# A two-layer macaron transformer on eight cores: GpSimd splits the weights in pieces of 256 columns and begins at the second layer norm, and the output weights are loaded ahead of the wait for the slopes

## The chip, the cores and the metric

The kernel runs on 8 cores of one Trainium2 chip. Each core has five engines with queues of their own: TensorE (PE in the profile), VectorE (DVE), ScalarE (ACT), GpSimd (POOL) and SyncE (SP), which here only issues transfers. They are ordered by semaphores alone. The metric is the device time of the slowest core, in microseconds; lower is better.

## The reference

The input is 4 sequences of 512 tokens by 512 numbers, all float32. `_layernorm` subtracts the mean and divides by the deviation. Six residual steps follow each other:

```python
x = x + 0.5 * _L0_ffn_ref(_layernorm(x), L0_ffn_route_w, L0_ffn_A, L0_ffn_Bw)
x = x + _L0_attn_ref(_layernorm(x), L0_attn_Wq, L0_attn_Wkv, L0_attn_Wo)
x = x + 0.5 * _L0_ffn_ref(_layernorm(x), L0_ffn_route_w, L0_ffn_A, L0_ffn_Bw)
x = x + 0.5 * _L1_ffn_ref(_layernorm(x), L1_ffn_W_base, L1_ffn_b_base, ..., L1_ffn_active)
x = x + _L1_attn_ref(_layernorm(x), L1_attn_w_qkv, L1_attn_b_qkv, L1_attn_w_out, L1_attn_b_out)
x = x + 0.5 * _L1_ffn_ref(_layernorm(x), L1_ffn_W_base, L1_ffn_b_base, ..., L1_ffn_active)
```

- `_L0_ffn_ref`: the best of 8 experts by a routing product, whose low-rank product (rank 16) is weighted by the logit.
- `_L0_attn_ref`: 32 heads of 16 with one shared key and value (`Wkv` is 512 x 32), a slope times the distance as bias, causal softmax, output product with `Wo`.
- `_L1_ffn_ref`: a full 512 x 512 product and four active low-rank experts of 16, mixed by a softmax. Which four is read from `active`.
- `_L1_attn_ref`: 32 heads with keys and values of their own, biases and slopes, causal softmax, output product.

## The kernel before

Two cores share a sequence. Up to the second attention's keys both compute the whole sequence of 512 tokens in four tiles of 128; from there each takes its own 256 queries. The steps run in an order written out by hand (`START_ORDER`, `MIDDLE_ORDER`, `LAST_ORDER`), tiles in two groups of two, and every engine walks the same list of steps.

**Split weights.** Products that need float32 accuracy are made of three fast ones (`thrice`): a matrix is split into a high part, which is the float32 value rounded to the type fp32r, and a low part, which is the rest. The high part is a cast, the low part a subtraction of two SBUF tensors. ScalarE and VectorE split the first weights (`w_kv0`, `w_q0`). GpSimd splits all later ones: the first attention's output weights `w_o0` (L1284, L1286), and then ten halves of 128x1024 each (`HALVES`; `load_half` L1224, `split_half` L1238 and L1240): `w_q1`, `w_v1`, `w_o1`, `w_k1` and `w_base`. For each half GpSimd waits for its load into `staged`, casts it, waits for the cast, subtracts, waits for that, and issues the load of the next half. The halves of `w_q1` and `w_o1` go back to DRAM (`cut_dram`). The last two, of `w_base`, are written where the first attention's query weights lie, so they wait for its projections.

**When GpSimd starts.** After small work at the start (masks, the key parts, the slopes' parts at L1267 to L1277) its queue waits for the fifth projection of the first attention to be cut (`lo_done`, L1281). It then loads the first half and splits `w_o0`.

**SP's queue.** It issues the loads of x and the first weights, then those of the small tensors down to `pos_col` (L1389), and then waits for the key parts (L1391), stores them three times, waits for the slopes, stores these to DRAM, waits for that store, loads them back (L1317), and then issues the loads of `w_o0`'s raw form `o0` and of three biases (L1399 to L1402). Then come the stacks of queries for the attention.

**From 18 to 62 us.** VectorE finishes the first feed-forward step and the attention's layer norm `p_` (nine tiny instructions for each tile and then `xhat`, L949). The second pair of tiles is normalised last. Behind that, VectorE's queue holds `picks()` (L1155 to L1173): sixteen small instructions, each waiting for the one before, that build the selection of the active experts. Behind them stands `act_low` (L958) of the second pair of tiles, and TensorE's `project_group` of these tiles waits for it. Five projections of queries and keys follow. Each is cut into three bfloat16 parts by ScalarE and VectorE (`high`, `middle`, `low`; VectorE at L1041, L1043, L1046) and moved into place by DMA.

**The first attention, 62 to 185 us.** Eight units of four heads. For each, TensorE computes scores for the row maxima (L548, L550), VectorE reduces them out of PSUM (L1057) and cuts the maxima into three parts in four small instructions (`split_max`, L1068 to L1074), TensorE turns them (L560), ScalarE copies them (L835), SP moves them into the query stack (L1323), and only then are the final scores made (L585), exponentiated (L843) and multiplied with the values (L601). After each second unit one chunk is normalised in three VectorE instructions (L1091, L1098, L1100).

Of the kernel before, what the change touches and what calls it, by code (L numbers as in the profile page):

```python
# [22 lines left out]
F32 = mybir.dt.float32  # L23
# [3 lines left out]
ALU = mybir.AluOpType  # L27
# [4 lines left out]
P = 128  # L32
BATCH, SEQ, D = 4, 512, 512
SHARERS = CORES // BATCH
KC = D // P
QT = SEQ // P
# [97 lines left out]
def macaron(nc, w, out):  # L134
# [20 lines left out]
    with ctx:  # L155
# [14 lines left out]
        b_qk1 = sb("b_qk1", [P, 2 * CHUNKS])  # L170
        b_o1 = sb("b_o1", [P, D])
# [223 lines left out]
        with nc.Block() as block:  # L395
# [820 lines left out]
            def _(pool):  # L1216
# [6 lines left out]
                def load_half(i):  # L1223
                    pool.dma_start(staged[:], w[HALVES[i][0]].rearrange("(c p) m -> p c m", p=P)[:, :, half_cols(i)]).then_inc(got_staged, 16)  # L1224

                def split_half(i):
# [10 lines left out]
                    pool.wait_ge(got_staged, (i + 1) * 16)  # L1237
                    pool.tensor_copy(h, staged[:]).then_inc(split1, 1)  # L1238
                    pool.wait_ge(split1, 2 * i + 1)
                    pool.tensor_tensor(l, staged[:], h.bitcast(F32), ALU.subtract).then_inc(split1, 1)  # L1240
                    pool.wait_ge(split1, 2 * i + 2)
# [38 lines left out]

                pool.wait_ge(AT["m_"]["lo_done"], len(HEAD0))  # L1281
                load_half(0)
                pool.wait_ge(got_raw0[2], 16)
                pool.tensor_copy(w_o0[0][:], o0[:]).then_inc(high0, 1)  # L1284
                pool.wait_ge(high0, 3)
                pool.tensor_tensor(w_o0[1][:], o0[:], w_o0[0][:].bitcast(F32), ALU.subtract).then_inc(low0, 1)  # L1286
                pool.wait_ge(low0, 3)
# [14 lines left out]
            def _(sp):  # L1302
                def chunks(name):
                    return w[name].rearrange("(c p) m -> p c m", p=P)
# [83 lines left out]
                sp.dma_start(pos_row[:], w["pos_row"].partition_broadcast(P)).then_inc(got_pos, 16)  # L1388
                sp.dma_start(pos_col[:], w["pos_col"]).then_inc(got_pos, 16)  # L1389

                sp.wait_ge(key_cut, 3)  # L1391
# [6 lines left out]
                load_slopes(ATT0)  # L1398
                sp.dma_start(o0[:], chunks("wo0")).then_inc(got_raw0[2], 16)  # L1399
                sp.dma_start(b_qk1[:], w["bqk1"]).then_inc(got_bias, 16)  # L1400
                sp.dma_start(b_v1[:], w["bv1"]).then_inc(got_bias, 16)
                sp.dma_start(b_o1[:], w["bo1"].partition_broadcast(P)).then_inc(got_bias, 16)  # L1402
                s = AT["m_"]
# [100 lines left out]
```

## Time and profile before

| | us |
|---|---|
| median of 3 runs | 375.39 (370.51 to 377.54) |
| profiled execution | 373.05 |
| its span, slowest core (core 7) | 371.2 |
| spans of the eight cores | 354.6 to 371.2 |
| mean granted TensorE clock, core 7 | 0.829 |

| engine | busy us | share of the span |
|---|---|---|
| TensorE | 317.6 | 86% |
| VectorE | 224.4 | 60% |
| ScalarE | 126.0 | 34% |
| GpSimd | 79.9 | 22% |

By the page's chain of the work that ended last, TensorE holds 64% of the span and VectorE 22%. In a row of the profile, the line number is that of the program before, the engine is PE, DVE, ACT, POOL or SPq (SP's queue), and the tiles are written as output<-inputs. The clock is told as a share of full speed, 2.4 GHz.

### The profile page before, as it was taken

The numbers are of one execution on the slowest core, as the hardware profiler recorded it, in microseconds if no ns is written. First come the engines' busy times: TensorE is split into PE (matmuls) and PEld (weight loads), VectorE is DVE, ScalarE is ACT, GpSimd is POOL, SyncE is SP. The second block draws the span as 40 slices with busy tenths as digits, with TensorE's granted clock in tenths as the row PEclk, the third lists the DMA queues.
The fourth block names the chain that finished last, engine by engine and source line by source line (L and its number), as shares of the span: only waits on it lengthen the run. The fifth ranks groups of instructions, "written<-read, shape, count | busy, mean of one in ns | idle before, by whom it ended". The sixth has DMA issues, their size and how long they took to land.

```text
span 371.2 us, 5288 instructions; the slowest of 8 cores (354.6 to 371.2 us)
## 1 busy us (share of the span) xinstructions
PE 317.6 (86%) x1912; PEld 186.3 (50%) x1912; DVE 224.4 (60%) x631; ACT 126.0 (34%) x220; POOL 79.9 (22%) x98
## 2 busy tenths in 40 slices
PE   1956997979999799799978999999839897979596
PEld 1736972333343143134655686789525454545374
DVE  4899438755776866610998626614766685731832
ACT  1251472325554254351011110225474343541010
POOL 1320000973656544300010000003522220000000
PEclk9988667668888678778879896999988998978669
DMA  7633041144655262000081001101621542200001
GB/s 187 192 67 112 21 139 64 59 173 119 205 164 197 70 230 90 20 28 2 0 241 12 3 0 28 30 0 51 206 64 45 152 147 75 82 23 3 0 0 57
DMA packets 22402, 31.15 MB, mean 84 GB/s; under 512 B 6175, under 2 KB 14396, under 8 KB 22115
## 3 DMA queue, kind: packets, MB, share of 16 engines
q1 hardware_dynamic: 18249, 18.23, 17.2%
q0 software_dynamic: 4128, 12.59, 10.3%
q8 instruction: 15, 0.25, 0.3%
q14 instruction: 10, 0.08, 0.1%
HBM read 15.74 MB, written 4.99 MB: 56 GB/s over the span
## 4 chain that ended last, share of the span: by engine, by line
PE 64%; DVE 22%; ACT 4%; issue 4%; DMA 3%; SPq 2%; ACTq 0%; DVEq 0%
PE Y L401 15%; PE S L401 8%; DVE neg_max L1057 8%; PE Y L601 7%; PE Y L548 6%; PE S L585 5%; PE Y L427 4%; PE Y L550 3%; PE S L419 3%; PE S L577 2%; PE S L588 2%; PE Y L471 2%; PE S L610 2%; DMA Qs<-nm_rows 2%; PE Y L448 2%
## 5 line engine op out<-in xcount | busy, mean ns | idle before, releaser
L1057 DVE TENSOR_REDUCE neg_max<-Y 128x1 f32<-128x512 f32 (+3 forms) x136 | 81.1, 653 | 42.0 <-PE Y L550 41.6
L843 ACT ACTIVATE probs<-S 128x1024 f32<-128x1024 f32 (+1 forms) x80 | 62.0, 806 | 35.1 <-PE S L585 14.2
L601 PE MATMUL Y<-probs,vv 128*32 128x128 f32 (+5 forms) x512 | 45.3, 435 | 1.2 <-ACT probs L843 0.9
L387 POOL DMA_DIRECT2D Ks<-k_parts x32 | 16.3, 516 | 96.7 <-DVE k_parts L1046 75.0
L548 PE MATMUL Y<-k_all,Qs 102*128 102x128 bf16 (+3 forms) x128 | 34.5, 354 | 2.9 <-DVE neg_max L1057 2.6
L585 PE MATMUL S<-Qs,k_all 105*128 105x512 bf16 x80 | 33.9, 460 | 0.8 <-ACT probs L843 0.7
L427 PE MATMUL Y<-ident,xhat 128*128 128x128 f32 x88 | 15.7, 333 | 16.5 <-DVE xhat L949 16.5
L548 PE MATMUL Y<-Ks,Qs 102*128 102x256 bf16 (+1 forms) x64 | 19.0, 346 | 7.1 <-DVE neg_max L1057 5.7
L550 PE MATMUL Y<-causal,identb 128*128 128x128 bf16 (+2 forms) x88 | 24.8, 282 | 0.0
L548 PEld LDWEIGHTS Y<-k_all,Qs 102*128 102x128 bf16 x128 | 13.1, 113 | 22.0 <-DVE neg_max L1057 10.1
L585 PEld LDWEIGHTS S<-Qs,k_all 105*128 105x128 bf16 x80 | 8.6, 108 | 29.0 <-issue 14.4
L427 PEld LDWEIGHTS Y<-ident,xhat 128*128 128x128 f32 x88 | 12.8, 172 | 19.7 <-DVE xhat L949 10.8
L577 PE MATMUL S<-Qs,Ks 105*128 105x256 bf16 (+3 forms) x128 | 17.1, 259 | 4.3 <-DMA Qs<-nm_rows 4.3
L601 PEld LDWEIGHTS Y<-probs,vv 128*32 128x32 f32 x512 | 10.7, 114 | 19.8 <-ACT probs L843 11.3
L1111 DVE RECIPROCAL den<-S 128x128 f32<-128x128 f32 x6 | 5.7, 954 | 21.6 <-PE S L610 21.6
L835 ACT CAST nm_rows<-Y 48x128 bf16<-48x128 f32 (+1 forms) x16 | 4.1, 256 | 42.3 <-PE Y L560 42.3
L857 ACT COPY o_raw<-Y 128x512 f32<-128x512 f32 (+1 forms) x16 | 7.7, 479 | 31.4 <-PE Y L601 31.4
L958 DVE TENSOR_TENSOR act_low<-Y,act_high 128x512 fp32r<-128x512 f32 x14 | 9.1, 686 | 14.9 <-ACT act_high L752 14.8
L752 ACT CAST act_high<-Y 128x512 fp32r<-128x512 f32 x14 | 7.8, 590 | 23.8 <-PE Y L427 23.7
L550 PE MATMUL Y<-causal_own,identb 128*128 128x256 bf16 (+1 forms) x48 | 15.5, 323 | 0.0
L588 PE MATMUL S<-causal_t,identb 128*128 128x512 bf16 x32 | 15.1, 473 | 0.0
L752 ACT COPY xT<-Y 128x512 f32<-128x512 f32 x8 | 4.5, 587 | 31.3 <-PE Y L427 31.3
(231 smaller groups left out, 674.2 us busy)
## 6 DMA issues: line engine op xcount, KB each, us to landing
Qs<-q_parts SPq DMA_DIRECT2D x32, 96.0 KB, 2.1
Ks<-k_parts POOLq DMA_DIRECT2D x32, 96.0 KB, 2.2
Qs<-q_parts SPq DMA_DIRECT2D x32, 48.0 KB, 1.9
x<-in_x SPq DMA_DIRECT2D x4, 256.0 KB, 5.2
w_q<-in_wq SPq DMA_DIRECT2D x1, 1024.0 KB, 10.5
w_o<-in_wo SPq DMA_DIRECT2D x1, 1024.0 KB, 7.1
staged<-in_w_q POOLq DMA_DIRECT2D x2, 512.0 KB, 5.0
staged<-in_w_v POOLq DMA_DIRECT2D x2, 512.0 KB, 4.8
```

The costliest lines, as they stand in the source:

```text
L387: eng.dma_start(stack[0:SLOPE0, n % STACKS, j, :], slots[(n % 2) * UH + j::CH]).then_inc(out_sem, 16)
L401: last = pe.matmul(dst, a, b, start=start and i == 0, stop=stop and i == len(factors) - 1)
L427: last = pe.transpose(Y[t][:, k * P:(k + 1) * P], xhat[:, t, k * P:(k + 1) * P], ident[:])
L548: pe.matmul(view[:, i, :], queries(at, n)[0:MAX0, j, tile_of(qt)], keys(at, n, j, MAX0, slice(0, wide)), start=i == 0, stop=False)
L550: pe.matmul(view[:, :, wide - masked:wide], identb[:], mask[:].unsqueeze(1).broadcast_to([P, len(heads), masked]), start=False, stop=True) ...
L577: pe.matmul(bank[:, b, :], keys(at, n, j, USED, tile_of(kt)), queries(at, n)[:, j, kt * at.width:at.queries], start=b == 0, stop=False)
L585: last = pe.matmul(bank, keys(at, n, 0, USED, tile_of(kt)), queries(at, n)[:, :, tile_of(qt)], start=True, stop=qt != kt)
L588: last = pe.matmul(bank, identb[:], causal_t[:].unsqueeze(1).broadcast_to([P, UH, P]), start=False, stop=True)
L601: last = pe.matmul(pO[32 * j:32 * (j + 1), kt * at.width:at.queries], v, probs_for(at, kt, j), start=kt == 0, stop=kt == QT - 1)
L752: act.copy((xT if tag in ("a_", "b_") else act_high)[:, :, tile_of(t)], Y[t][:].rearrange("p (k q) -> p k q", k=KC)).then_inc(s["xt_high"], 1)
L843: act.activation(probs_of(at, kt, members), scores_view(at, i), ACT.Exp, scale=SCORE_SCALE).then_inc(s["exp_done"], 1)
L1057: dve.tensor_reduce(neg_max[:, qt, heads[0]:heads[0] + m], turning[at.at[item] % 3][:, 0:m * wide].rearrange("p (h k) -> p h k", h=m), AX. ...
```

## The change

Three edits, all in the part of GpSimd and in SP's queue.

- The splits are made in pieces. A cast of 128x1024 or 128x2048 becomes four, one for each block of 128 rows of the weight; they have 256 columns for a half and 512 for `w_o0`. The subtractions have 256 columns each, four for a half and eight for `w_o0`. Only the last piece counts up the semaphore, so the pieces follow each other with no wait.
- GpSimd no longer waits for the fifth projection before it splits. The load of the first half is issued as soon as its small work is done, and the split of `w_o0` waits for the attention's four normalised tiles (`xhat` of `p_`) instead.
- SP issues the loads of `o0` and of the three biases right after `pos_col`, ahead of the wait for the key parts.

```diff
--- before.py
+++ after.py
@@ -1235,9 +1235,13 @@
                     if name == "w_base":
                         pool.wait_ge(AT["m_"]["proj"], len(HEAD0))
                     pool.wait_ge(got_staged, (i + 1) * 16)
-                    pool.tensor_copy(h, staged[:]).then_inc(split1, 1)
+                    for k in range(KC):
+                        last = pool.tensor_copy(h[:, k], staged[:, k])
+                    last.then_inc(split1, 1)
                     pool.wait_ge(split1, 2 * i + 1)
-                    pool.tensor_tensor(l, staged[:], h.bitcast(F32), ALU.subtract).then_inc(split1, 1)
+                    for k in range(KC):
+                        last = pool.tensor_tensor(l[:, k], staged[:, k], h[:, k].bitcast(F32), ALU.subtract)
+                    last.then_inc(split1, 1)
                     pool.wait_ge(split1, 2 * i + 2)
                     if i + 1 < len(HALVES):
                         load_half(i + 1)
@@ -1278,12 +1282,17 @@
                                  slope_parts[:].unsqueeze(1).unsqueeze(3).broadcast_to([HEADS, TERMS // PARTS, PARTS, SEQ])
                                  ).then_inc(slope_wide, 1)
 
-                pool.wait_ge(AT["m_"]["lo_done"], len(HEAD0))
                 load_half(0)
+                pool.wait_ge(F["p_"]["xhat"], QT)
                 pool.wait_ge(got_raw0[2], 16)
-                pool.tensor_copy(w_o0[0][:], o0[:]).then_inc(high0, 1)
+                for k in range(KC):
+                    last = pool.tensor_copy(w_o0[0][:, k], o0[:, k])
+                last.then_inc(high0, 1)
                 pool.wait_ge(high0, 3)
-                pool.tensor_tensor(w_o0[1][:], o0[:], w_o0[0][:].bitcast(F32), ALU.subtract).then_inc(low0, 1)
+                for k in range(KC):
+                    for half in (slice(0, D // 2), slice(D // 2, D)):
+                        last = pool.tensor_tensor(w_o0[1][:, k, half], o0[:, k, half], w_o0[0][:, k, half].bitcast(F32), ALU.subtract)
+                last.then_inc(low0, 1)
                 pool.wait_ge(low0, 3)
                 for i in range(len(HALVES)):
                     split_half(i)
@@ -1387,6 +1396,10 @@
                 sp.dma_start(w_b1[Z1:Z1 + 1, :], w["b_base"].rearrange("(a d) -> a d", a=1)).then_inc(got_raw1, 16)
                 sp.dma_start(pos_row[:], w["pos_row"].partition_broadcast(P)).then_inc(got_pos, 16)
                 sp.dma_start(pos_col[:], w["pos_col"]).then_inc(got_pos, 16)
+                sp.dma_start(o0[:], chunks("wo0")).then_inc(got_raw0[2], 16)
+                sp.dma_start(b_qk1[:], w["bqk1"]).then_inc(got_bias, 16)
+                sp.dma_start(b_v1[:], w["bv1"]).then_inc(got_bias, 16)
+                sp.dma_start(b_o1[:], w["bo1"].partition_broadcast(P)).then_inc(got_bias, 16)
 
                 sp.wait_ge(key_cut, 3)
                 for k in range(3):
@@ -1396,10 +1409,6 @@
                 sp.dma_start(slope_dram.rearrange("k h t -> h k t"), slope_rows[:]).then_inc(got_rows, 16)
                 sp.wait_ge(got_rows, 16)
                 load_slopes(ATT0)
-                sp.dma_start(o0[:], chunks("wo0")).then_inc(got_raw0[2], 16)
-                sp.dma_start(b_qk1[:], w["bqk1"]).then_inc(got_bias, 16)
-                sp.dma_start(b_v1[:], w["bv1"]).then_inc(got_bias, 16)
-                sp.dma_start(b_o1[:], w["bo1"].partition_broadcast(P)).then_inc(got_bias, 16)
                 s = AT["m_"]
                 load_stack(ATT0, 0)
                 terms_done(sp, ATT0, HEAD0.index(("K", 0)))
```

## Rows read from the trace of the kernel before

**Rows 1.** Busy time by stretch, core 7: length, busy us (instructions) by engine, clock, DMA
```profile
73.30:88.02 14.72, 12.45 (x78) 4.68 (x74) 9.57 (x15) 5.92 (x8) 9.36 (x8) 0.74 0.45 142
88.02:99.16 11.14, 11.14 (x78) 4.35 (x74) 7.16 (x15) 5.92 (x8) 5.64 (x5) 0.81 0.42 129
99.16:111.11 11.95, 11.22 (x78) 4.34 (x74) 8.28 (x17) 5.92 (x8) 7.50 (x5) 0.81 0.66 213
111.11:125.06 13.95, 11.66 (x78) 4.13 (x74) 10.97 (x18) 5.92 (x8) 7.50 (x8) 0.80 0.52 173
125.06:139.40 14.34, 13.31 (x78) 4.72 (x74) 9.50 (x17) 5.92 (x8) 8.79 (x8) 0.68 0.50 161
139.40:151.06 11.66, 11.56 (x78) 4.12 (x74) 8.69 (x19) 5.92 (x8) 4.81 (x4) 0.81 0.22 79
```

**Rows 2.** Timeline, VectorE, core 7: start, us, line, operation, shapes, count [idle]
```profile
73.92 0.17 DVE L1070 TENSOR_TENSOR nm_rest<-neg_max,nm_parts 128x16 f32<-128x16 f32 x1
...
74.12 2.21 DVE L1072 CAST nm_parts<-nm_rest 128x16 bf16<-128x16 f32 x1
...
99.82 1.06 DVE L1074 TENSOR_TENSOR nm_parts<-nm_rest,nm_parts 128x16 bf16<-128x16 f32 x1
...
117.55 2.66 DVE L1091 TENSOR_TENSOR oT<-oT,den 128x512 f32<-128x512 f32 x1
...
125.29 2.27 DVE L1070 TENSOR_TENSOR nm_rest<-neg_max,nm_parts 128x16 f32<-128x16 f32 x1
...
151.72 2.21 DVE L1072 CAST nm_parts<-nm_rest 128x16 bf16<-128x16 f32 x1
```

**Rows 3.** Timeline of GpSimd, core 7
```profile
66.23 1.91 POOL L1284 CAST w_o_high<-w_o 128x2048 fp32r<-128x2048 f32 x1
...
68.23 4.51 POOL L1286 TENSOR_TENSOR w_o_low<-w_o,w_o_high 128x2048 fp32r<-128x2048 f32 x1
...
73.92 2.37 POOL L1240 TENSOR_TENSOR cut_low<-staged,cut_high 128x1024 fp32r<-128x1024 f32 x1
...
151.52 2.37 POOL L1240 TENSOR_TENSOR w_base_low<-staged,w_base_high 128x1024 fp32r<-128x1024 f32 x1
```

**Rows 4.** Timeline of TensorE, core 7, the second projection group
```profile
37.20 0.55 PE L401 MATMUL S<-act_high,w_q_high 128*128 128x256 f32 x1 [3.20 <-issue]
```

**Rows 5.** Timeline of VectorE, core 7, 32 to 53 us
```profile
32.03 0.48 DVE L1155 MEMSET wzT<- 1x512 f32 x1 [0.16 <-issue]
...
35.50 0.28 DVE L1173 TENSOR_SCALAR bias_bc<-ones,rb 16x128 f32<-16x128 f32 x1
...
35.81 1.29 DVE L958 TENSOR_TENSOR act_low<-Y,act_high 128x512 fp32r<-128x512 f32 x2
...
52.23 0.69 DVE L1046 TENSOR_TENSOR q_parts<-rest,q_parts 128x512 bf16<-128x512 f32 x1 [2.36 <-ACT q_parts L811]
```

**Rows 6.** Timeline of core 0, 13 to 21 us, VectorE and GpSimd
```profile
13.65 0.47 DVE L977 TENSOR_SCALAR gate<-number,pick,mx 128x8 f32<-128x8 f32 x2
...
16.42 1.14 POOL L1263 TENSOR_TENSOR key_parts<-key_rows,key_parts 1x512 bf16<-1x512 f32 x1
...
16.70 1.38 DVE L977 TENSOR_SCALAR gate<-number,pick,mx 128x8 f32<-128x8 f32 x2
...
19.28 2.74 POOL L1277 COPY slope_rows<-slope_parts 32x3072 bf16<-32x3072 bf16 x1
...
20.93 0.27 DVE L939 TENSOR_SCALAR ln_ve<-ln_mean_var 128x1 f32<-128x1 f32 x2
```

**Rows 7.** Waits and timeline of SP's queue, core 7
```profile
SPq L1393 <- POOL key_parts L1264: 4.0, 1, 4.0
...
23.78 0.40 SPq L1399 DMA_DIRECT2D w_o<-in_wo  x1
...
25.23 1.34 SPq L1402 DMA_DIRECT2D b_o<-in_bo  x1
```

**Rows 8.** The page's DMA issues: KB each, us to landing
```profile
Qs<-q_parts SPq DMA_DIRECT2D x32, 96.0 KB, 2.1
```

## The prediction

> **What bounds the kernel now.** I read the cores' spans first, then the page's chain, then the two stretches that the change touches: the first attention, where GpSimd splits weights now, and the projections ahead of it, where it will. No row of the page looks alarming about GpSimd. It is busy for 22% of the span and nearly nothing on the page's chain of work is its own. What it costs shows in VectorE's rows instead. The busy time by unit of the attention [rows 1] is one row for each of the units of four heads, cut where VectorE begins to split the maxima. The quick ones take 11.14 us (11.66 with one chunk normalised in them), the others 11.95, 13.95, 14.34 and 14.72. VectorE's timeline [rows 2] says why: the small instructions of the split have 128x16 elements and need some 0.17 us (the one at 73.92), yet L1072 took 2.21 at 74.12 and at 151.72, L1070 took 2.27 at 125.29, L1074 1.06 at 99.82, and L1091 2.66 where its shape needs 0.69 (the last line of [rows 5]). GpSimd's timeline [rows 3] has the other half: its subtraction ran from 73.92 to 76.29, and the VectorE instruction that began at 74.12 ended at 76.33, just behind it. The instruction at 73.92, which began together with it, was not held. So a VectorE instruction that needs what GpSimd holds waits for the end of the GpSimd instruction. Reductions out of PSUM go on unharmed all the while.
>
> This is on the path. TensorE can't turn the maxima, ScalarE can't copy them and SP can't send them before the split is done, and a unit cannot begin without them. What each hold costs, unit against unit [rows 1]: 14.72 - 11.14 = 3.6, 11.95 - 11.14 = 0.8, 13.95 - 11.66 = 2.3, 14.34 - 11.14 = 3.2. The long holds of the split cost more than their own length (3.6 + 3.2 = 6.8 for 2.0 + 2.1, a factor of 1.65), and these two rows also show the lowest granted clocks, 0.74 and 0.68 against 0.81. The hold at 151.72 falls in the unit cut off here; by that factor it cost 3.3. Together 13.2 us of the 371.2 are lost to GpSimd's splits. That is the most the change can win on this core.
>
> **The change part by part.** *Start and pieces.* The new wait stands at the head of everything that GpSimd has left to do; only the first half's load is now issued ahead of it. GpSimd waits for four normalised tiles instead of the fifth projection. The last of them is written just before VectorE's memset at 32.03 [rows 5], so the output weights are split from 32.0, not 66.23 [rows 3]. A piece: the subtraction takes 4.51 us for 2048 columns and 2.37 for 1024 [rows 3], that is 2.1 ns a column and some 0.2 fixed, so 256 columns take 0.6 to 0.75; a cast of 512 columns takes 0.5 (1.91 / 4). Four casts and eight subtractions: 6.4 us with none of the fixed part paid again, 8 with all of it. GpSimd's own length costs nothing: the last base weights were ready at 153.9 [rows 3] and the step that wants them comes only after this attention.
>
> *What stands there.* This is the price. From 32.03 to 35.78 VectorE runs sixteen tiny dependent instructions (the first and the last of them in [rows 5]), the choice of the active experts, each waiting for the one before. Behind them in its queue stands act_low at 35.81, and TensorE's second projection group waits for that: it sat idle 3.20 us and began at 37.20 [rows 4]. Nothing covers this; each microsecond on the sixteen is a microsecond on the path. Are they of a form that is held? A tensor_scalar of 128x8, two of which need 0.47 on the undisturbed cores, took 1.38 for two on core 0 beside a GpSimd subtraction that ended at 17.56; two of 128x1 took 0.27 in the middle of a GpSimd copy [rows 6]. So the one-element ones (four) and the memset go free, and eleven are exposed: casts and tensor_scalars of 2 to 128 columns and three two-input instructions, like those of [rows 2]. Twelve GpSimd pieces lie from 32.0 on. If one exposed instruction slips in at each boundary, as the one at 73.92 did [rows 2], the eleven need eleven pieces of some 0.6 plus their own length: about 7.7 us from 32.7 to 40.3, where they needed 3.1. That is 4.5 us lost. Bounds: if several slip in at each boundary, 0.5; if GpSimd lets none in within its two runs, they come after 38.6 to 40 and the loss is 6. I take 4.5, since the one boundary that the rows show passed one instruction.
>
> The Trainium skill (SBUF — State Buffer, Who interferes with whom) says that VectorE and GpSimd share one pair of ports as an exclusive lock held for the whole instruction, and that casts, copies and tensor_scalars in a two-port mode and two-input instructions contend while reductions don't. The trace agrees with it, by the 2.21 us and the unharmed reductions; by this rule the pieces shorten each hold and also multiply the occasions for one, which is the sum made above.
>
> *The projections, 37 to 62.* GpSimd's splits of the first halves lie here, 40 us and on. Seven exposed VectorE instructions stand here, each held for at most 0.7. Before the last, VectorE idled 2.36 us [rows 5], there are shorter gaps ahead of it, and TensorE runs its projections without waiting for them. I cost this at nothing; without that cover it would be up to 2.
>
> *The attention afterwards.* Nine periods of the splitting take from 73.92 to 151.52, 8.6 us each [rows 3]; six more instructions in each make it some 9.2, of which 4.0 are splitting. Begun at 40.1, the tenth half ends at about 40 + 4 + 9 x 9.2 = 127, so the last quarter of the attention is nearly free. Seven places remain that can be hit: six splits of the maxima and a chunk normalised. GpSimd is busy 4.0 of 9.2 us and a place is some 0.9 long, so about half are hit, 3.5. A hit costs from half a piece, 0.3, to one piece for each of its four instructions, 2.4; I take 1.1, as a hit can begin anywhere in a run and the run ends. With a factor of 1.45, between the plain price of the short hold and 1.65, this is 5.6 us, bounds 1 and 12.
>
> *The moved transfers.* Four issues took 2.8 us of SP's time, from 23.78 to 26.57 [rows 7]. They pass SP's waits for the keys, for the slopes and for the slopes' round trip, and now stand ahead of the first, where SP waited 4.0 us anyway: nothing. A megabyte now runs from about 13 to 21 us beside the tail of the first loads; what it delays, the slopes' round trip, is wanted only at 55. The first half's load likewise moves to 21. Both at nothing, at most 0.5.
>
> **Sum.** -13.2 + 5.6 + 4.5 = -3.1 us. The profiled execution took 373.05 (span 371.2 and 1.85 around it); it comes to 370.0. It lay 2.3 under the median of the runs shown, 375.39, so the predicted median is 372.3, told as 372. The sum is that of the slowest core, and I take the same core to stay the slowest.
>
> **Rivals.**
> 1. *The holds vanish.* If several VectorE instructions pass at each boundary, the choice of experts loses 0.5 and the attention keeps 1: -13.2 + 1.5 = -11.7. A middle of this case, -9.5, gives 366. For it: pieces a quarter as long, and the instruction that passed at 73.92. Against it: at that boundary GpSimd was waiting for a semaphore of its own, which its pieces no longer do.
> 2. *The lock passes from piece to piece (the other side).* GpSimd's next piece is queued already, VectorE's next instruction waits for a semaphore first. Then a run of pieces holds like the long instruction did: a mean rest of 1.9 us, times 3.5 hits, times 1.65, is 11; the choice of experts loses 6. -13.2 + 11 + 6 = +3.8, 379; it decides as soon as fewer than one instruction passes for each piece. If TensorE's granted clock is low for longer behind the longer idle time, as in the two dear rows of [rows 1], it reaches 383.
> 3. *Transfers collide.* The loads of the queries took 2.1 us to land [rows 8]; twenty of them lie at 43 to 59, now beside half-megabyte loads and stores of the split. The first is wanted at 55 and landed near 49, so this speaks against it; if it comes with a dearer first attention, 2.5 us are lost and the time is 375, as before.
>
> The page GPSIMD Engine Reference of the Trainium skill (2.1 Instruction dispatch) says that a GpSimd core goes on with the next instruction as soon as its own share is finished. No run here shows that yet; it bears on rival 2 and is why I don't put that lower.
>
> **How the numbers follow.** Forecast 0.47, rival 1 0.26, rival 2 0.13, rival 3 0.14. The forecast's own range is 368 to 376. Rival 1 ends at 364 (361.4 and the 2.3), rival 2 at about 380; the range 364 to 380 leaves out the outer ends of both. About what a measurement of this kernel can tell is 2%, 7.5 us. Faster by more than that (under 367.9) takes most of rival 1: 0.25. Slower (over 382.9) takes the worst of rival 2: 0.06. The rest, 0.69, is within 2%.
>
> **What would show it.** In the profile after: the sixteen small instructions last 8 us instead of 3.75, and TensorE's idle time before the second projection group is near 7.7 us instead of 3.20 (under 4: rival 1; over 9: rival 2). No VectorE instruction of the splits lasts over 0.9 us (over 2: rival 2). The units behind 127 us take 11.1 each. GpSimd's last subtraction ends near 127. SP's wait for the keys is 1.2 us. The forecast is wrong most easily in how many VectorE instructions pass at the boundary of two pieces, which no row of before shows, and which enters both 4.5 and 5.6.

## The result and the profile after

The change makes the kernel faster. Its median is 370.3 us (20 runs, 361.1 to 380.9) against 374.3 for the kernel before (20 runs). The ratio of the two is 0.975, with a 95% interval of 0.970 to 0.980. Timed a second time on another chip (the run "c1" below), the same kernel gave 0.986 [0.980, 0.991]. My 372 was 1.7 us too slow; the time lies in the range. But I gave most of the chance to a change of under 2%.

The ratio is not that of the two medians, as it leaves out the 13 executions of the changed kernel in which a part of the cores took longer, in 12 of them at a TensorE clock under 0.87 (the profiled one among them, so that its span of 370.9 us can't be set against the one of before, while the single steps below can), and keeps the other seven, of 361.1 to 366.3 us. On the side of the kernel before, the profiled execution of 373.05 us counts, though its cores 6 and 7 had 0.844 and 0.829; in the second timing no core of either kernel had under 0.88 in the executions that count. The 0.986 is therefore the cleaner measure of the change, and a part of the 0.975 is clock. Spans and clocks by core, after:

```profile
core 0: 359.9 us, clock 0.903
...
core 5: 353.7 us, clock 0.906
core 6: 370.9 us, clock 0.841
core 7: 369.0 us, clock 0.835
```

Core 6 is the slowest now, no longer core 7.

**The sixteen small instructions.** VectorE's timeline, core 6, where [rows 5] had them:

```profile
35.13 0.48 DVE L1155 MEMSET wzT<- 1x512 f32 x1 [0.16 <-issue]
35.65 0.14 DVE L1156 TENSOR_SCALAR prior<-prior 16x1 f32<-16x1 f32 x1
...
36.82 0.51 DVE L1159 TENSOR_TENSOR act_f<-act_f,act_n 128x4 f32<-128x4 f32 x1
37.37 0.15 DVE L1161 TENSOR_SCALAR row_i<-part_i 128x1 int32<-128x1 int32 x1
...
40.23 0.67 DVE L1168 TENSOR_TENSOR sel_er<-sel_e,sel_r 128x32 f32<-128x32 f32 x1
...
42.26 0.71 DVE L1173 TENSOR_SCALAR bias_bc<-ones,rb 16x128 f32<-16x128 f32 x1
```

GpSimd's timeline of the same stretch, and TensorE's, which waits for what stands behind them:

```profile
35.04 2.28 POOL L1289 CAST w_o_high<-w_o 128x512 fp32r<-128x512 f32 x4 [14.08 <-DVE xhat L949]
37.41 5.48 POOL L1294 TENSOR_TENSOR w_o_low<-w_o,w_o_high 128x256 fp32r<-128x256 f32 x8
```
```profile
44.39 0.55 PE L401 MATMUL S<-act_high,w_q_high 128*128 128x256 f32 x1 [7.35 <-issue]
```

They last 7.84 us (35.13 to 42.97), where before they took 3.75. From L1166 on each takes 0.61 to 0.71, about the length of one subtraction piece (5.48 / 8 = 0.69), whatever its own size. The four one-element casts and tensor_scalars keep their 0.14 to 0.15; the two-input instruction of one element, L1172, is held for 0.64.

**The attention.** Busy time by stretch, core 7, one row for each unit, cut as in [rows 1] and at the same clock as there:

```profile
66.50:80.02 13.52, 10.96 (x45) 4.39 (x45) 8.74 (x19) 5.06 (x7) 7.74 (x13) 0.58 0.44 157
80.02:91.29 11.27, 11.22 (x78) 4.35 (x74) 7.36 (x16) 5.93 (x8) 8.32 (x16) 0.81 0.44 153
91.29:105.18 13.89, 12.45 (x78) 4.73 (x74) 8.79 (x16) 5.93 (x8) 9.63 (x16) 0.74 0.40 105
...
129.25:141.62 12.37, 12.37 (x78) 4.45 (x74) 7.47 (x16) 5.93 (x8) 4.20 (x8) 0.74 0.11 35
141.62:153.30 11.68, 11.58 (x78) 4.13 (x74) 8.70 (x19) 5.93 (x8) 0.00 (x0) 0.81 0.04 14
```

The second and the last unit are close to their free length (11.14 and, with a chunk normalised, 11.66 before). The one from 129.25 took 12.37 where I had forecast 11.1 for all behind 127: GpSimd was still splitting in it (eight pieces, 4.20 us). The holds of over 2 us are gone. What is left of them is this, VectorE's timeline of core 6, a split of the maxima that fell into a run of pieces:

```profile
92.63 0.42 DVE L1068 CAST nm_parts<-neg_max 128x16 bf16<-128x16 f32 x1
93.09 0.18 DVE L1070 TENSOR_TENSOR nm_rest<-neg_max,nm_parts 128x16 f32<-128x16 f32 x1
93.30 0.60 DVE L1072 CAST nm_parts<-nm_rest 128x16 bf16<-128x16 f32 x1
93.93 0.66 DVE L1074 TENSOR_TENSOR nm_parts<-nm_rest,nm_parts 128x16 bf16<-128x16 f32 x1
```

Its four instructions take 1.86 us, some 1.1 more than unheld, and none more than 0.7.

**What is new.** The first unit is long on every core, 12.5 to 14.9 us. The timelines of core 0, GpSimd, SP and TensorE, show what the maxima's transfer meets in it:

```profile
66.70 0.78 POOL L1224 DMA_DIRECT2D staged<-in_w_v  x1 [0.30 <-POOL cut_low L1243]
...
67.47 0.75 POOL L1250 DMA_DIRECT2D w_q_cut<-cut_high  x1
...
67.72 0.82 SPq L1332 DMA_DIRECT2D Qs<-nm_rows  x1
...
68.14 0.84 POOL L1250 DMA_DIRECT2D w_q_cut<-cut_low  x1
...
72.65 0.61 PE L585 MATMUL S<-Qs,k_all 105*128 105x512 bf16 x1 [1.53 <-DMA Qs<-nm_rows]
```

SP sends the maxima (12 KB) at 67.72, in the midst of the 2.3 us in which GpSimd issues a load and two stores of half a megabyte each (66.70 to 68.98). TensorE can use them at 72.65, 4.9 us later. The busy time by stretch of this core gives a DMA share of 1.00 and 402 GB/s in between, and a clock of 0.50:

```profile
70.00:72.00 2.00, 1.12 (x4) 0.18 (x4) 1.99 (x4) 0.00 (x0) 0.09 (x1) 0.50 1.00 402
```

The page's chain by line, after, has a DMA as one of its larger entries (on the page of before this transfer holds 2%):

```profile
PE Y L401 16%; PE S L401 8%; PE Y L601 7%; DVE neg_max L1057 7%; PE Y L548 6%; PE S L585 5%; DMA Qs<-nm_rows 5%; PE Y L427 3%; PE Y L550 3%; PE S L419 3%; PE S L577 2%; PE Y L448 2%; PE Y L471 2%; PE S L588 2%; PE S L610 2%
```

### The profile page after: what moved, and what is told of

The parts are those of the page before. It is cut to its first block, busy times and chain, and to the rows that moved or that the text cites. A ratio compares the mean times of both kernels' runs of the same rounds, so it can differ in the third digit from the quotient of the medians.

```text
span 370.9 us, 5359 instructions; the slowest of 8 cores (353.7 to 370.9 us)
## 1 busy us (share of the span) xinstructions
PE 314.9 (85%) x1912; PEld 183.6 (50%) x1912; DVE 223.9 (60%) x631; ACT 125.8 (34%) x220; POOL 90.0 (24%) x168
## 4 chain that ended last, share of the span: by engine, by line
PE 63%; DVE 19%; DMA 6%; ACT 4%; issue 4%; SPq 2%; ACTq 0%; DVEq 0%
PE Y L401 16%; PE S L401 8%; PE Y L601 7%; DVE neg_max L1057 7%; PE Y L548 6%; PE S L585 5%; DMA Qs<-nm_rows 5%; PE Y L427 3%; PE Y L550 3%; PE S L419 3%; PE S L577 2%; PE Y L448 2%; PE Y L471 2%; PE S L588 2%; PE S L610 2%
## 5 line engine op out<-in xcount | busy, mean ns | idle before, releaser
L387 POOL DMA_DIRECT2D Ks<-k_parts x32 | 16.3, 516 | 100.2 <-DVE k_parts L1046 77.7
L427 PE MATMUL Y<-ident,xhat 128*128 128x128 f32 x88 | 14.5, 316 | 15.9 <-DVE xhat L949 15.9
L427 PEld LDWEIGHTS Y<-ident,xhat 128*128 128x128 f32 x88 | 11.9, 163 | 18.8 <-DVE xhat L949 11.3
L601 PEld LDWEIGHTS Y<-probs,vv 128*32 128x32 f32 x512 | 10.7, 114 | 20.1 <-ACT probs L843 11.8
L577 PE MATMUL S<-Qs,Ks 105*128 105x256 bf16 (+3 forms) x128 | 16.1, 252 | 4.7 <-DMA Qs<-nm_rows 4.7
L401 PE MATMUL S<-act_high,w_q_high 128*128 128x256 f32 x36 | 10.9, 302 | 7.4 <-issue 7.4
```

The source lines that it names most:

```text
L387: eng.dma_start(stack[0:SLOPE0, n % STACKS, j, :], slots[(n % 2) * UH + j::CH]).then_inc(out_sem, 16)
L401: last = pe.matmul(dst, a, b, start=start and i == 0, stop=stop and i == len(factors) - 1)
L427: last = pe.transpose(Y[t][:, k * P:(k + 1) * P], xhat[:, t, k * P:(k + 1) * P], ident[:])
L577: pe.matmul(bank[:, b, :], keys(at, n, j, USED, tile_of(kt)), queries(at, n)[:, j, kt * at.width:at.queries], start=b == 0, stop=False)
L601: last = pe.matmul(pO[32 * j:32 * (j + 1), kt * at.width:at.queries], v, probs_for(at, kt, j), start=kt == 0, stop=kt == QT - 1)
```

## The experiments

Ratios are to the kernel before on the same chip. The kernels of one call share a chip: e1 to e4; e5, e6 and e8; c1, c2, e7b and e9, the last two calls on the same one.

Before a ratio is read, look at the granted clocks behind it. On the chip of e1 to e4 all eleven executions of the kernel before had cores under 0.87, and so had all six of e2, but none of those that count for e1, e3 and e4. So the ratios of these three flatter them: e1 and c2 are the same kernel, and gave 0.949 on that chip and 0.970 on the other. What agrees between the chips is the mean of the eight spans, taken over those executions in which no core was under 0.87: 356.8 for the change in its first timing and 356.1 in c1, 349.2 for e1 and 349.3 for c2. By kernel (e2 has no such execution):

| | before | e8 | e3 | c1 | e6 | e4 | e9 | e7b | e5 | c2 |
|---|---|---|---|---|---|---|---|---|---|---|
| executions | 23 | 10 | 3 | 6 | 6 | 6 | 6 | 5 | 5 | 4 |
| mean of the spans, us | 361.5 | 361.5 | 360.0 | 356.1 | 353.1 | 353.0 | 353.0 | 352.9 | 351.1 | 349.3 |

Below, the profiled executions of four of them stand with the means of their eight cores, every core at 0.89 or more. e8 is timed like the kernel before and stands for it. "First split" is VectorE's first L1068; "seven units" runs from it to the eighth split; "rest" is from there to the first residual addition (L1022); "holds" is what L1068 to L1074 and the chunks' three instructions take beyond their unheld length; "wait" is TensorE's for the maxima's transfer. "Slowest" is the longest of the eight spans.

| us | sixteen | first split | seven units | rest | holds | wait | mean span | slowest |
|---|---|---|---|---|---|---|---|---|
| e8 (as before) | 3.7 | 61.0 | 85.7 | 31.3 | 9.7 | 2.1 | 360.4 | 363.6 |
| e3 (early start alone) | 11.8 | 69.5 | 80.1 | 27.1 | 4.0 | 0.7 | 359.3 | 366.4 |
| c1 (the change) | 7.8 | 65.0 | 80.5 | 27.1 | 2.7 | 3.1 | 355.8 | 357.8 |
| c2 (after the sixteen) | 3.7 | 60.7 | 77.4 | 27.7 | 2.5 | 1.4 | 348.9 | 354.0 |

**e1: GpSimd begins after the sixteen.** One line of the change, everything else kept:

```diff
-                pool.wait_ge(F["p_"]["xhat"], QT)
+                pool.wait_ge(s_pick, PICKS)
```

> The change, with one wait altered: GpSimd begins to split when VectorE has finished its sixteen small instructions (about 36 us), not when the tiles are normalised (32). Theory (the change pays 4.1 us at the sixteen instructions and wins that and more in the attention): the sixteen take 3.75 us again instead of 7.84, TensorE's idle time before the second projection group is 3 to 4 us instead of about 7, and the time is 3 to 4 us below the changed kernel's, a ratio to the kernel before of about 0.965 against 0.975. Rival A (the 4 us are covered or given back, as GpSimd then splits 4 us later into the attention): the sixteen are fast, the ratio stays 0.975. Rival B (TensorE waits there for something else): the idle time stays near 7 us.

Measured: 358.7 us, the median of all eight executions; the four that count for the ratio took 352.4 to 357.6. The ratio is 0.949 [0.939, 0.958], against a kernel before with cores at lower clocks, as said above. The sixteen take 3.74 again, and TensorE is idle 3.32 ahead of the second projection group (timeline of TensorE, core 0):

```profile
38.06 0.48 PE L401 MATMUL S<-act_high,w_q_high 128*128 128x256 f32 x1 [3.32 <-issue]
```

The loss at the sixteen is real, and it is avoidable. But the seven units came out shorter too, 77.5 us in the mean, which no theory had. This could have been luck in where the splits fell, so I ran it again with the change itself beside it, below.

**e2: the pieces alone.** The kernel before, with its late start, and the diff's loops in `split_half` and for `w_o0`.

> The kernel before with the pieces of 256 and 512 columns alone: same start of GpSimd, transfers not moved. Theory (a hold lasts to the end of a piece, and a new one can come at each of the four split instructions): no VectorE instruction of the splits lasts over 0.9 us, holds add to 3 to 4 us in the first attention instead of 9.4, ratio 0.98 to 0.985. Rival A (the early start is what wins, the pieces only exchange one long hold for several short ones): holds still 7 us or more, ratio 0.995 to 1.0.

Measured: 0.989 [0.982, 0.995], 369.1 us against 373.2 in the mean of the executions that count, with cores under 0.87 in every execution of both. The holds fall from 9.7 (e8) to 4.5 us, the longest from 2.2 to 0.6. A run of pieces does not hold VectorE as the whole instruction did.

**e3: the early start alone.** The change with whole casts and subtractions, as before; one of the four places:

```diff
-                for k in range(KC):
-                    last = pool.tensor_copy(w_o0[0][:, k], o0[:, k])
-                last.then_inc(high0, 1)
+                pool.tensor_copy(w_o0[0][:], o0[:]).then_inc(high0, 1)
```

> The change without the pieces: early start and moved transfers, but casts and subtractions of the whole half or matrix. Theory: the sixteen small instructions now meet a cast of 1.9 us and a subtraction of 4.5 us, they end near 39 to 40 us, a loss of 3 to 4 us; the attention has holds of up to 2.2 us again but only until about 125 us, some 5 to 6 us of them instead of 9.4; ratio 0.99 to 1.0. Rival A (the start wins, not the pieces): ratio near 0.975 like the changed kernel.

Measured: 0.984 [0.977, 0.991]. The sixteen take 11.78 us, a loss of 8.0, twice what I expected. The timelines of VectorE and GpSimd on core 0 show each hold with its end:

```profile
32.76 1.89 POOL L1284 CAST w_o_high<-w_o 128x2048 fp32r<-128x2048 f32 x1 [10.59 <-DVE xhat L949]
...
33.54 1.13 DVE L1157 CAST act_f<-act_i 128x4 f32<-128x4 int32 x1
...
34.71 0.17 DVE L1158 TENSOR_SCALAR act_n<-act_f 128x4 f32<-128x4 f32 x1
34.73 4.50 POOL L1286 TENSOR_TENSOR w_o_low<-w_o,w_o_high 128x2048 fp32r<-128x2048 f32 x1
34.91 4.33 DVE L1159 TENSOR_TENSOR act_f<-act_f,act_n 128x4 f32<-128x4 f32 x1
39.28 0.15 DVE L1161 TENSOR_SCALAR row_i<-part_i 128x1 int32<-128x1 int32 x1
39.30 1.04 POOL L1238 CAST cut_high<-staged 128x1024 fp32r<-128x1024 f32 x1
...
40.41 2.34 POOL L1240 TENSOR_TENSOR cut_low<-staged,cut_high 128x1024 fp32r<-128x1024 f32 x1
40.58 2.20 DVE L1165 CAST rank_f<-rank_i 128x8 f32<-128x8 int32 x1
```

L1157 ends with the cast (34.67 and 34.65), L1159 with the subtraction (39.24 and 39.23), L1165 with the next half's (42.78 and 42.75). One exposed instruction slips in between cast and subtraction (L1158), the next is held to the end, and the chain is still there when the first half's split begins, whose cast and subtraction hold one more each (L1163 at 39.66 for 0.70, and L1165). The 0.984 is not a gain of this size: the kernel's three executions at full clocks took 367.3 us in the mean, the kernel before on the other chip 367.3 and 367.8 in its two timings, and the mean of the spans differs by 1.5 us.

The row of e3 in the table shows more. Its seven units and its rest are as short as those of the change (80.1 and 27.1 against 80.5 and 27.1), with whole instructions and 4.0 us of holds against 2.7. Its wait for the maxima is only 0.7 us against 3.1: on core 0 the second pair of stores goes out at 60 to 61, well ahead of the first split at 69.5. So the early start alone takes the attention from 117.0 to 107.2 us, and the pieces, in the change, shorten it no further: they save 1.3 us of holds, and the wait is 2.4 us longer. What they are worth beside the early start is the sixteen, 11.8 against 7.8 us there and 3.9 in the mean of the spans. In the attention the two parts take away the same holds (9.7 to 4.5 by the pieces alone, to 4.0 by the early start alone, to 2.7 by both).

**e4: the sixteen under cover.** The change, with the sixteen (`s`) put last in the order written out by hand, behind the second pair's `act_low`:

```diff
-START_ORDER = "AABABBAAABcABBskB"
+START_ORDER = "AABABBAAABcABBkBs"
```

> The change with the sixteen small instructions moved behind act_low of the second pair of tiles in the order by hand (letter s after the last B). They are then still held, but TensorE's second projection group no longer stands behind them. Theory: TensorE's idle time before that group falls from about 7 us to under 1.5, their result is wanted only 8 us later; 6 to 7 us less than the changed kernel, ratio 0.955 to 0.96. Rival A (the sixteen only become late for TensorE's choice of experts at 45): idle time of 2 to 4 us turns up there, ratio 0.965 to 0.97. Rival B (something else paces this stretch): no gain, 0.975.

Measured: 359.7 us, 0.962 [0.954, 0.970]; in the mean of the spans 3.1 us less than the change. They still last 6.7 us, but begin at 36.3 and are not ahead of `act_low`; TensorE's idle time ahead of the second group is 1.6 us and the first split is at 61.7. By the first split, 3.3 of the 4.0 us are back (61.7 against 65.0 in c1). So they were a price of the place, not of the instructions.

**e5: both remedies.** e4 with e1's wait.

> Both improvements at once: the sixteen small instructions stand behind act_low, and GpSimd begins to split only when they are done (about 39 us). Theory: TensorE's idle time before the second projection group is under 1.5 us, the sixteen take 3.75 us and are covered, 2 us less than the kernel with GpSimd's later start alone (ratio to the kernel before 0.949), so 0.94 to 0.945. Rival (where GpSimd's runs and the half-megabyte transfers fall in the attention matters as much as the two microseconds): 0.95 or above, with longer waits for the transfer of the maxima or more held instructions to show for it.

Measured: 357.2 us, 0.970 [0.966, 0.974]. The arrival is earlier still, 58.0, yet the first unit takes 13.6 us and the seven units 82.6. The DMA issues of core 0, and its SP and VectorE timelines:

```profile
Qs<-q_parts SPq DMA_DIRECT2D x32, 96.0 KB, 5.5
```
```profile
49.58 12.39 SPq L387 DMA_DIRECT2D Qs<-q_parts  x13
62.01 12.15 SPq L1332 DMA_DIRECT2D Qs<-nm_rows  x2
```
```profile
57.85 0.18 DVE L1068 CAST nm_parts<-neg_max 128x16 bf16<-128x16 f32 x1
```

The split of the maxima begins at 57.85 but they leave SP only at 62.01, since SP's queue is still sending queries; these now take 5.5 us to land (3.7 to 5.5 on the eight cores; 2.1 in [rows 8]). GpSimd had issued its load and two stores at 55 to 57. The same three transfers hit something else: this is rival 3 as I had written it. The expected 0.94 to 0.945 rested on the 0.949 of the other chip. Against c2, the same kernel without the moved sixteen and also at 0.970, the second remedy brings nothing.

**e6: stores of a quarter.** The change, storing only the first of four blocks of each split half (three quarters of these second-layer weights are left out and the first quarter stands in for them; the arithmetic is unchanged in length):

```diff
-                            pool.dma_start(cut_dram[name][p, :, :, cols], cut[p][:].bitcast(F32)).then_inc(cut_stored, 16)
+                            pool.dma_start(cut_dram[name][p, :, 0, cols], cut[p][:, 0, :].bitcast(F32)).then_inc(cut_stored, 16)
```

> The change with a quarter of the stores to DRAM: of each half of w_q1 and w_o1 only the first 128 rows are written back, and the later loads read this quarter four times (so those weights are not the right ones; times are read for the transfers alone). Theory (the first units of the attention are long in the changed kernel because the small transfer of the maxima queues behind half-megabyte transfers): TensorE's waits for that transfer fall from 3.1 us on the mean of the cores to under 1.5, the stretch from the first split of the maxima to the last falls from 83.5 to some 81 us. Rival (they are long for TensorE's clock, low after its idle time): the waits fall, the stretch stays within 1 us of 83.5.

Measured: 358.7 us, 0.976 [0.971, 0.980]. The wait for the maxima's transfer falls from 3.1 to 0.9 us, and the seven units take 77.7 instead of 80.5 in c1 (the 83.5 of the expectation was of the execution with four cores at some 0.84). Nothing but the stores' size was changed (and with it the transfers that read them back, from 171 us on). TensorE still sits idle 7.2 to 7.6 us ahead of the second projection group, so a low clock behind that idle time, the rival, is not what these 3 us were. The stores cost the change some 3 us of the attention.

The other profiles agree. Where the maxima left SP within 2 us behind the issue of a store, TensorE waited over 0.3 us for them in 47 of 48 units, 1.4 in the mean; where no store was issued in the 7 us ahead or the 3 us behind, in 8% of 483, 0.1 in the mean.

**e8: the moved loads.** The kernel before with the four loads of SP moved as in the change.

> The kernel before with the four transfers moved ahead of the wait for the key parts, and nothing else. Theory: nothing waits for them, ratio 1.0, SP's wait for the keys 1.2 us instead of 4.0. Rival (a megabyte beside the first loads delays the slopes' or the weights' landing): the sixteen small instructions begin over 0.5 us later and the ratio is 1.002 or more.

Measured: 0.999 [0.996, 1.003]. They cost and bring nothing that can be measured.

**c1 and c2: the change and e1 again, on one chip.**

> The changed kernel itself, on the chip of the three that follow, as their measure. Theory: a ratio to the kernel before of 0.97 to 0.98, the sixteen small instructions 7.8 us, the stretch from the first split of the maxima to the last near 83 us.

> GpSimd begins when the sixteen small instructions are done, beside the changed kernel this time. Theory (4.1 us at the sixteen, and fewer meetings of the maxima's transfer with the stores by the later phase): 6 to 9 us less than the changed kernel, stretch of 77 to 79 us again. Rival (the short stretch of the first such run was luck): 3 to 4 us less, stretch of 82 us or more.

Measured: c1 360.9 us, 0.986 [0.980, 0.991], less of a gain than expected, and 80.5 us for the seven units; c2 355.9 us, 0.970 [0.966, 0.974], 5.0 us less, between the two answers that I had expected. The seven units of c2 are again short, 3.1 us shorter than those of the change, so it was not luck. Its first unit takes 11.8 us against 14.1. It also has the higher granted clock in it (0.69 against 0.62 in the mean of the cores); how much of the 2.3 us is the transfer and how much the clock is not separated. The timelines of core 0, c2:

```profile
60.80 0.80 POOL L1224 DMA_DIRECT2D staged<-in_w_q  x1 [0.30 <-POOL w_v_low L1243]
...
70.39 0.75 POOL L1250 DMA_DIRECT2D w_q_cut<-cut_high  x1
71.05 0.84 POOL L1250 DMA_DIRECT2D w_q_cut<-cut_low  x1
```
```profile
62.84 12.28 SPq L1332 DMA_DIRECT2D Qs<-nm_rows  x2
```

Here only a load lies near the maxima at 62.84 (TensorE uses them at 66.05, with no wait), and the two stores come 8 us later. GpSimd starts 4 us later and the attention 4 us earlier, and this moves the stores out of the first unit's way. c2 (which is e1) and e5 are the fastest kernels found, both at 0.970; each beats the change and the kernel before.

**e7b: pieces of 128 columns.** The change with each piece cut in two.

> The change with pieces half as wide (casts and subtractions of 128 columns in the halves, 256 and 128 for the output weights). Theory (about one held instruction passes at each boundary, so that the sixteen small ones cost one piece each): they take 5.5 to 6.5 us instead of 7.84, no hold in the attention is over 0.4 us, 1 to 2 us are won against the changed kernel. Rival (short pieces are taken through together, or cost mostly their fixed part): 7.5 us or more for the sixteen.

Measured: 359.1 us, 0.978 [0.973, 0.983], and the sixteen take 5.38, as expected. The exposed ones take about a piece each again, and a piece is 0.35 (cast) to 0.42 us (subtraction), by GpSimd's timeline, core 0:

```profile
32.49 2.80 POOL L1292 CAST w_o_high<-w_o 128x256 fp32r<-128x256 f32 x8 [9.88 <-DVE xhat L949]
...
35.38 6.70 POOL L1297 TENSOR_TENSOR w_o_low<-w_o,w_o_high 128x128 fp32r<-128x128 f32 x16
```

The holds in the attention fall to 1.1 us, but the wait for the maxima rises to 3.7, so that the seven units take 79.8 us, only 0.7 less than the change's. The 1.8 us between the medians are as expected, though the intervals of the two ratios still overlap. GpSimd pays for it: 16 pieces take 6.70 us where 8 took 5.48.

**e9: stored halves first.** e4 with the four halves that are written back split ahead of the others, so that their stores might be done before the attention.

> The change with the sixteen small instructions behind act_low, and the order of the ten halves changed: the four that are stored back to DRAM come first, between 40 and 78 us, then the six that stay in SBUF. Theory (the stores are what delays the maxima's transfer: a quarter of them brought the stretch from 83.5 to 77.7 us): the waits for that transfer are under 1.5 us on the mean and gone after 80 us, the stretch is 77 to 79 us, the ratio to the kernel before is 0.95 to 0.955. Rival (the loads delay it just as much, or the early stores now delay the queries' loads of the projections): stretch 81 us or more, or the first split of the maxima 1 us later than the 61.7 us of the same order without this; ratio 0.962 or more.

Measured: 359.1 us, 0.977 [0.973, 0.982], and no shorter first unit: 14.0 us, wait 2.7. The forecast of this order missed: on core 0 the second half's stores went out at 59 to 61, 5 us before the first maxima (65.4), so they were put where they hurt as well. That speaks against the order as a remedy, not against the stores as the cause; the waits of the fourth unit and behind are indeed gone.

## Why the prediction came out as it did

**The sixteen (+4.5): right.** The term measured 4.1 in the profiles (7.83 - 3.74), with the mechanism as told: one exposed instruction to a piece, the one-element ones and the memset free, TensorE idle 7.0 to 7.6 us (cores 7, 6 and 0) where 7.7 was forecast. e3 and e7b are the same rule at other piece lengths. The Trainium skill (SBUF — State Buffer, Who interferes with whom) says that whoever issues first has the shared ports for the whole instruction and the other blocks fully; the trace agrees, by the 4.33 us of L1159 in e3, 0.01 past the end of GpSimd's subtraction. It is also what lets the two take turns: while GpSimd's piece runs, VectorE's next instruction is queued at the lock and comes next. The turn-taking is read from the rows; that this is its reason is an inference.

**The holds (-13.2 + 5.6 = -7.6): a hold is as I told, the size too small, and the cause of the gain only in part the pieces.** By c1 against e8, seven units and rest fell by 5.2 + 4.2 = 9.4 us, and this with 1.0 more of waiting for the maxima; the holds alone brought about 10.4. Their sum fell by 9.7 - 2.7 = 7.0, so 1.5 us for each us held, inside the 1.45 and 1.65 that I used. By this factor 4.1 us are left, where I told 5.6 (3.5 hits at 1.1 with the factor 1.45): hits and rests together were 2.7, not 3.9. The 13.2 lost before was low as well: the five holds that it counts are 9.0 us, all those of core 7 10.0; and by the same factor the 9.7 of e8's mean core is 14.4. That the holds alone brought 10.4 rests on adding the wait back, which no run did by itself. Part of the factor is TensorE's clock: behind the first unit the granted clock of the seven rises from 0.94 in e8 to 0.98 in c1. And e3 shows that the early start with whole instructions already takes the holds to 4.0 us and the attention to 107.2.

**The transfers (nothing, at most 0.5): wrong, the step that failed.** The moved loads cost nothing (e8). What I did not look at was that the halves' own load and stores move by some 30 us too (the first stores from 77 to 46). I had asked only whether the queries' loads would be late, and gave that 0.14 as rival 3. In the change it is the maxima's transfer that they meet: the wait rises by 1.0 us, and the first unit from 11.5 to 14.1. e6 and c2 each take some 3 us off the seven units by taking these stores away, one by size and one by time (c2 with the reserve on the clock made above). It was hidden in the total because the holds brought more than told.

**The slowest core.** I took the same core to stay the slowest and its gain to be the kernel's. The holds strike each core differently, so the cores of e8 differ by 7.0 us (356.6 to 363.6) and those of c1 by 4.2 (353.6 to 357.8). The mean span falls by 4.6, the slowest by 5.8. Over all executions at full clocks the mean falls by 5.3 and the time by 6.1 (367.3 to 361.2), so this part of the gain is about 1 us. A sum for one core can't have it.

**The sum.** By these runs: +4.0 for the arrival, -9.4 for the attention, +0.7 behind it, -1.2 for the slowest against the mean: -5.9 (the spans give -5.8). I told -3.1, about half. The second timing has 6.2 between its medians, the first 4.0 (and 2.5% by the ratio, 9 us of the 374, of which a part is clock). That 370.3 came so near to 372 is partly luck. The 372 was worked out from an execution in which cores 6 and 7 had 0.844 and 0.829, and 370.3 is the median of 20, of which 12 had such cores too. Of the seven others, five took less than 364, where my range begins. What I had given 0.69, a change within 2%, is what the cleaner timing shows.

**The rivals.** Rival 1 (holds vanish) falls: the sixteen lose 4.1 and the attention keeps some 4, where it had 0.5 and 1. Rival 2 (the lock passes from piece to piece) falls: no hold was over 0.6 us. Its page, GPSIMD Engine Reference of the Trainium skill (2.1 Instruction dispatch), by which a core goes on with the next instruction at once, does no harm here: the four casts of `w_o0` take 2.28 us, so they follow each other closely, and VectorE gets one turn at each boundary all the same, by the rows of the sixteen. Rival 3 was there as a cost beside the forecast, not in its place.

**Other signs.** The four loads issue from 15.11 to 18.39 on core 7, where I reckoned with 2.8 us, and SP then has no wait for the keys left (1.2 forecast); this cost nothing. The projections' cover held: c2 has GpSimd at work from 36 to 60 and its first split at 60.7 (e8: 61.0). GpSimd's last subtraction ends at 130 to 138 on the eight cores, not at 127: nine periods on core 6 take from 42.95 to 130.78, 9.8 us each against my 9.2, and part of each is a wait for a load. GpSimd's timeline, core 6:

```profile
42.95 1.43 POOL L1239 CAST cut_high<-staged 128x256 fp32r<-128x256 f32 x4
...
130.78 1.42 POOL L1239 CAST w_base_high<-staged 128x256 fp32r<-128x256 f32 x4 [4.06 <-DMA staged<-in_w_base]
132.28 2.77 POOL L1243 TENSOR_TENSOR w_base_low<-staged,w_base_high 128x256 fp32r<-128x256 f32 x4
```

**What stays open.** The ratio of the change differs between two chips (0.975 and 0.986); the clocks of the kernel before account for the direction, and by how much is not known, as in the first timing only its profiled execution has its clocks on record. Whether the change itself makes such low clocks rarer is open too: on the chip of e1 to e4 the kernel before had them in 11 of 11 executions and e4 in none of 6, on the other chip the kernel before in 4 of 27. Why c2's rest is 0.6 us longer than the change's was not looked into; GpSimd still splits there until 135 to 146 us, and the holds behind the eighth split are 0.5 us in c2 and none in c1. That the maxima wait behind the stores' packets, and not for another part of the DMA path, is argued from the 402 GB/s and from e6, not shown packet by packet.

## What to carry to other kernels

A background job that shares a port with VectorE should be cut to pieces as short as the instructions it disturbs, and should not begin where VectorE runs a chain of tiny dependent instructions on the path: each of these then lasts one piece, here 4 us for a start 4 us earlier. Two remedies can take away the same loss: of 9.7 us of holds the pieces alone left 4.5, the early start alone 4.0 and both together 2.7. When the start of a background job is moved, write down where each of its transfers lands afterwards and which small transfer on the path it meets; a start that was a few us later was worth 5 us here. On several cores, count what a random disturbance does to the slowest core, not only to the mean. And compare the granted clocks of both sides before a ratio is believed: one and the same kernel gave 0.949 and 0.970.

## What the runs showed of the hardware that was not expected

- A piece boundary on GpSimd passes one exposed VectorE instruction even when GpSimd's next piece is queued: the sixteen, eleven of them exposed, lasted 7.8 us at 256-column pieces, 5.4 at 128 and 11.8 at whole instructions, against 3.7.
- GpSimd's length in pieces: four subtractions of 256 columns take 2.77 us against 2.37 for one of 1024 [rows 3], and 16 of 128 take 6.70 against 4.51 for one of 2048; about 0.13 to 0.15 us for each added piece.
- VectorE is held even if GpSimd's instruction works on a few partitions only: on core 6 of the changed kernel two tensor_scalars of 128x8 took 2.98 us beside the copy of 32 partitions, a place that both kernels have [rows 6], and this core began the sixteen at 35.1 where the others did at 32.5 to 33.7 (whether by this hold alone was not tested).

The timelines of VectorE and of GpSimd, core 6:

```profile
17.11 2.98 DVE L977 TENSOR_SCALAR gate<-number,pick,mx 128x8 f32<-128x8 f32 x2
```
```profile
17.32 2.74 POOL L1281 COPY slope_rows<-slope_parts 32x3072 bf16<-32x3072 bf16 x1
```

- A 12 KB transfer of SP needed 4.9 us until TensorE could use it beside one load and two stores of half a megabyte, and at most 3.2 us beside a load alone (c2, 62.84 to 66.05, with no wait).
